# Graph network, edge stage: the message stays in its PSUM bank until its high and low parts are formed

## The diff under test

The two SBUF buffers `mf` go. VectorE writes the message over layer 2's result in its PSUM bank, and both parts are formed from there. The gate product of tile j, which writes the other half of the bank ahead of layer 2, now waits for the low part (`v_ml`) of tile j - 2, where it waited for its message (`v_mf`). ScalarE and VectorE form each part directly after its message; ahead of it they did the edge features and the following gate or message first.

```diff
-            mf = [alloc(ph, f"u_message{k}", [P, D]) for k in range(2)]
...
                     def gate(g, s, j):
-                        need(pe, v_mf, 4 * g + j - 1)
+                        need(pe, v_ml, 4 * g + j - 1)
...
                     def high_message(g, s, j):
                         act.wait_ge(v_mf, 4 * g + j + 1)
                         need(act, p_c, 2 * (g - 1))
-                        nc.scalar.copy(mg[s][0][:, j, :], mf[j % 2][:]).then_inc(a_mh, 1)
+                        nc.scalar.copy(mg[s][0][:, j, :], QB[j % 2][:, 0:D]).then_inc(a_mh, 1)
...
# ScalarE's body
                         gated(g, s, 0)
+                        high_message(g, s, 0)
                         if ahead:
                             edge_high(g + 1, 1 - s)
-                        gated(g, s, 1)
                         if not early(g, 1):
                             sums(g - 1, 1 - s, 1)
-                        high_message(g, s, 0)
-                        gated(g, s, 2)
-                        high_message(g, s, 1)
-                        gated(g, s, 3)
-                        high_message(g, s, 2)
-                        high_message(g, s, 3)
+                        for j in range(1, G):
+                            gated(g, s, j)
+                            high_message(g, s, j)
...
                     def message(g, s, j):
                         dve.wait_ge(a_g, 4 * g + j + 1)
-                        need(dve, v_ml, 4 * g + j - 1)
-                        nc.vector.tensor_tensor(mf[j % 2][:], QB[j % 2][:, 0:D], gs[j % 2][:], ALU.mult).then_inc(v_mf, 1)
+                        nc.vector.tensor_tensor(QB[j % 2][:, 0:D], QB[j % 2][:, 0:D], gs[j % 2][:], ALU.mult).then_inc(v_mf, 1)
 
                     def low_message(g, s, j):
                         dve.wait_ge(a_mh, 4 * g + j + 1)
-                        nc.vector.tensor_tensor(mg[s][1][:, j, :], mf[j % 2][:], mg[s][0][:, j, :].bitcast(f32),
+                        nc.vector.tensor_tensor(mg[s][1][:, j, :], QB[j % 2][:, 0:D], mg[s][0][:, j, :].bitcast(f32),
                                                 ALU.subtract).then_inc(v_ml, 1)
...
# VectorE's body
                         message(g, s, 0)
+                        low_message(g, s, 0)
                         if ahead:
                             edge_low(g + 1, 1 - s)
                         message(g, s, 1)
-                        low_message(g, s, 0)
+                        low_message(g, s, 1)
                         message(g, s, 2)
-                        low_message(g, s, 1)
+                        low_message(g, s, 2)
                         if not late(g, 2):
                             add_first(g + 2, s, i + 1)
                         message(g, s, 3)
-                        low_message(g, s, 2)
                         low_message(g, s, 3)
```

## The computation

```python
h = jnp.concatenate([n_embed[senders], n_embed[receivers]], axis=-1)   # senders = src, receivers = dst
h = jnp.tanh(h @ W0 + b0)       # 512 -> 406
h = jnp.tanh(h @ W1 + b1)       # 406 -> 323
h = h @ W2 + b2                 # 323 -> 256
h = h * (e_embed @ Wg)          # e_embed: 50000 x 128, the gate
return _segment_mean(h, senders, n_embed.shape[0])
```

## The kernel as it stood

| | |
|---|---|
| time, median of 3 | 4883.07 us (4877.47 to 4891.43) |
| profiled execution: its time, its span | 4887.73 us, 4886.0 us |
| busy share of the span: PE, DVE, ACT, POOL | 81%, 76%, 63%, 61% |
| busy in 3300 to 3700 us: PE, DVE, ACT, POOL | 373.00, 272.49, 284.71, 318.62 us |
| granted TensorE clock, 3300 to 3700 us | 0.99 |
| mean of one in 2900 to 4500 us: gate L1764 (ACT), message L1882 (DVE) | 479, 422 ns |
| high part L1770 (ACT), low part L1886 (DVE) | 404, 420 ns |
| edge high L1759 (ACT), edge low L1855 (DVE), sums L1776 (ACT) | 608, 680, 598 ns |
| ACT waits at L1770 for the message, 2900 to 4500 us | 264.0 us in 88 waits |
| DVE waits at L1822 for the gathers, 2900 to 4500 us | 250.5 us in 88 waits |

### Profiler output for the unedited kernel

How to read it: one execution, slowest core, us unless ns; L and a number is a source line. 1 busy time by engine, 2 the same in 40 slices (tenths; PEclk the granted TensorE clock), 3 DMA queues, 4 the chain that set the end, 5 groups by cost and what they waited for, 6 DMA issues and landing times. The chain is left out here.

```text
span 4886.0 us, 84218 instructions
## 1 busy us (share of the span) xinstructions
PE 3948.7 (81%) x23542; PEld 3285.1 (67%) x23542; DVE 3705.0 (76%) x11627; ACT 3096.0 (63%) x7157; POOL 2988.9 (61%) x2765
## 2 busy tenths in 40 slices
PE   5788888886777479999999799999999999999200
PEld 3466666664555379999999687777877777777200
DVE  6888888887888589898998476666666666666564
ACT  6866666654555256666666477677777777767575
POOL 1055555557777455555555377777777777777332
PEclk9999999998999789999999899999999999999655
DMA  4244444448776589999999766666666666666696
GB/s 105 50 155 156 153 153 154 157 131 194 204 210 201 174 300 369 354 367 351 366 370 357 235 147 152 149 151 153 151 153 150 153 151 152 148 153 151 201 408 256
DMA packets 717981, 1007.82 MB, mean 206 GB/s; under 512 B 186918, under 2 KB 591354, under 8 KB 704238
## 3 DMA queue, kind: packets, MB, share of 16 engines
q0 software_dynamic: 160768, 323.45, 28.9%
q10 hardware_dynamic: 245565, 375.01, 21.3%
q1 hardware_dynamic: 311309, 305.32, 19.9%
HBM read 572.02 MB, written 431.82 MB: 205 GB/s over the span
## 5 line engine op out<-in xcount | busy, mean ns | idle before, releaser
L1464 PE MATMUL bank<-w0r,n_x1T 128*128 128x406 f32 x4704 | 905.1, 351 | 33.5 <-ACT n_pa L1512 30.0
L1464 PEld LDWEIGHTS bank<-w0r,n_x1T 128*128 128x128 f32 x4704 | 869.6, 190 | 58.3 <-ACT n_pa L1512 56.0
L1608 POOL DMA_INDIRECT out_x<-u_sums,u_row x392 | 643.1, 1640 | 144.3 <-issue 117.1
L635 POOL DMA_INDIRECT DS<-payload,rank_int x392 | 391.1, 998 | 540.0 <-DVE rank_int L809 449.9
L1660 PE MATMUL bank<-u_h,w1r 128*108 128x512 f32 (+1 forms) x2646 | 685.4, 403 | 0.0
L1340 POOL DMA_INDIRECT n_cg<-CT,n_last x392 | 446.4, 1139 | 174.4 <-issue 95.2
L1660 PEld LDWEIGHTS bank<-u_h,w1r 128*108 128x108 f32 (+1 forms) x2646 | 440.7, 173 | 127.6
L1591 POOL DMA_INDIRECT u_pa<-PA,key_int x392 | 387.1, 988 | 167.1 <-issue 124.5
L889 POOL DMA_INDIRECT xg<-XP,ds x392 | 409.9, 1046 | 122.0 <-issue 118.3
L1660 PE MATMUL bank<-w2r,u_h 108*128 108x256 f32 x3528 | 479.5, 280 | 0.0
L1591 POOL DMA_INDIRECT u_pb<-PB,key_int x392 | 381.3, 973 | 119.4 <-issue 119.1
(11 more groups left out here) (316 smaller groups left out, 10010.3 us busy)
## 6 DMA issues: line engine op xcount, KB each, us to landing
PA<-n_pa ACTq DMA_DIRECT2D x98, 816.0 KB, 6.1
PB<-n_pb ACTq DMA_DIRECT2D x98, 812.0 KB, 8.8
XP<-xps ACTq DMA_DIRECT2D x98, 528.0 KB
CT<-ct ACTq DMA_DIRECT2D x98, 528.0 KB, 3.6
n_xp<-XP SPq DMA_DIRECT2D x98, 528.0 KB
xin<-in_x SPq DMA_DIRECT2D x97, 512.0 KB
n_x<-in_x SPq DMA_DIRECT2D x97, 512.0 KB, 9.8
out_x<-n_x ACTq DMA_DIRECT2D x97, 512.0 KB, 4.9
```

Source lines behind the costliest of these rows:

```text
L635: pool.indirect_dma_start(out=DS, out_offset=bass.IndirectOffsetOnAxis(ap=ri[s][:, j:j + 1], axis=0), in_=PD[:, g * G + j, :], in_offset=N ...
L1464: o = nc.tensor.matmul(acc, xT[s][p][:, k, e], w0r[q][:, 2 * half + k, :], start=(n == 0), stop=(n == len(terms) - 1))
L1608: pool.indirect_dma_start(out=out, out_offset=bass.IndirectOffsetOnAxis(ap=si[s][:, j:j + 1], axis=0), in_=yo[s][:, j, :], in_offset=None, ...
```

## Expected

GpSimd's indirect transfers were taken to set the edge network's pace, TensorE close behind; 1.55 us of delay less 1.33 of slack left 0.22 us x 98 groups = 22 us, so 4883 + 22 = about 4905 us, range 4882 to 4940.

## On the chip

The kernel needs nearly the same time, 0.19% less.

| | before | after |
|---|---|---|
| median of 30 runs | 4885.83 us (4876.58 to 4902.46) | 4878.25 us (4863.34 to 4892.92) |
| ratio to before | | 0.9981, 95% interval 0.9973 to 0.9990 |
| span of the profiled execution | 4886.0 us | 4871.7 us |
| busy in 3300 to 3700 us: PE, DVE, ACT, POOL | 373.00, 272.49, 284.71, 318.62 us | 378.03, 281.58, 289.08, 318.65 us |
| TensorE clock there | 0.99 | 1.00 |

The account below looks back on a forecast made before the run.

Parts of the forecast that it names:

- GpSimd's indirect transfers set the pace at 18.08 us a group: Edge network, 2900 to 4500 us: GpSimd idles for almost nothing but 0.3 us of issue per transfer; nothing there gets shorter.
- TensorE is held up by 0.55 us at gate product 2, 1.43 at gate product 3, 1.55 in all: Gate products wait for low parts: product 2 starts near 7.55, not 7.00; product 3 near 9.85, not 8.42; restarts added.
- Edge high, the sums copy and gate 1: ScalarE's work after gate product 2 starts, ahead of message 1: 0.60, 0.58 and 0.47 us, to about 8.47.
- the 0.06 us for each restart of the weight loads: TensorE restarting weight loads after two waits may cost some 0.06 us each, taking 1.43 to 1.55.
- TensorE's slack absorbs 1.33 us: TensorE idles 117.3 us in 88.5 groups, mostly for the sum of gathered rows; this absorbs 1.33 of the 1.55 us.
- Some 0.22 us a group remain: Delay left per group after TensorE's slack; over 98 groups 22 us, with little for the start and end.
- The other side: Added waits stay within TensorE's 1.33 us and GpSimd keeps the pace: 4884 us; within 0.3% was given 0.38.
- the gathers' jitter: Edge network with no slack left: jitter of the gathers argues for slower, to some 4940 us.

## Looking back

### Why the prediction was wrong

**What came out.** I forecast 4905 us, 0.4% slower, with a range from 4882 us; 4878.25 us were measured where the kernel before had 4885.83 (ratio 0.9981, 0.9973 to 0.9990).

**The main cause.** GpSimd's list of gathers and scatters takes 17.84 us a group undisturbed. In the kernel before it took 18.08, as VectorE's sums of gathered rows, which read two SBUF tensors, held up the transfers that began just after them; with a little from other VectorE instructions this was 0.24 us a group. Each first sum waited there for the gathers to land, so it fell again and again on the scatter that began at the same moment. The change makes TensorE's loop longer, from about 16.4 us without waits to 17.93, by a wait for the low part of a message. That is just over GpSimd's 17.84, so TensorE sets the pace, the gathers are in ahead of the sums (their waits fell from 250.5 us to none), and the sums stay at a place in GpSimd's list where they stretch one gather by 0.08 us. A group fell from 18.08 to 17.93 us.

This is shown most directly by the old kernel with nothing but thirteen useless matmuls in each group (TensorE's loop 17.91 us): it ran at 0.9983 (0.9969 to 0.9997) of before, with no wait for a gather and 1 transfer in 100 groups stretched by over 0.25 us. With twelve (17.80 us, just under GpSimd's 17.84) it ran at 1.0015, with 56. And it is shown on the change itself: with the new order, the message in SBUF and the old wait the ratio was 1.0021, with the later wait 0.9985. That TensorE's loop came out 0.09 us above GpSimd's list, and not below it or far above, was luck: nothing in the prediction aimed at it.

**Step by step.**
- *GpSimd's indirect transfers set the pace at 18.08 us a group, and nothing on GpSimd gets shorter, so there is no way to a gain.* This is the step that failed. GpSimd did set the pace, but 0.24 of its 18.08 us were scatters and gathers stretched by the sums: a scatter that began 0.05 to 0.26 us after the first sum took 1.89 to 2.10 us, the others beside it 1.58. A mean of 1646 ns for one kind of transfer hid two durations. The mean of the scatters fell to 1602 ns though no transfer was changed.
- *TensorE is held up by 0.55 us at gate product 2, 1.43 at gate product 3, 1.55 in all.* Near: 0.53, 1.34 and 1.46 us in one group's timeline, 0.45, 1.27 and 1.38 in the mean of all. Two of its terms do not stand as written. Edge high, the sums copy and gate 1 add up to 1.65 us, which gives 8.70 and not 8.47; in the timeline after the change they overlap at their edges and end 1.36 us after the high part (3513.15 less 3511.79). And the 0.06 us for each restart of the weight loads was worked out from no row; both gate products that waited took 0.62 us, where 0.52 stood before.
- *Of that, TensorE's slack absorbs 1.33 us, its idle time per group.* Mis-sized: 17.93 less 1.46 gives a loop of 16.47 us without waits, so the slack against 18.08 was 1.61 us. The kernel with eight useless matmuls gives 16.38 and 1.70: its loop took 17.34 us while no sum waited, and a matmul 0.12. The idle time in the profile understates the slack; where the rest is booked was not traced.
- *Some 0.22 us a group remain, 98 groups x 0.22 = 22 us slower.* With the true slack even my 1.55 us fits under the old 18.08 (16.47 + 1.55 = 18.02), and the remainder changes its sign: 17.93 is 0.15 us under 18.08.
- *The other side: the added waits fit in the slack and GpSimd keeps the pace, 4884 us.* They did fit, but GpSimd did not keep the pace at 18.08: it ran at 17.93 once the collisions went.
- *With no slack left, the gathers' jitter argues for more time.* The reverse: with TensorE in front, groups were even, 17.92 to 17.94 us in the mean of each eight; with GpSimd in front single groups went from 17.84 us to 18.4.

**What was not the cause.** The message's place in PSUM: put back to SBUF with the rest of the change kept, a group took 17.95 us and the ratio was 0.9985. Low parts read from PSUM did not free GpSimd in the old order either: with messages 2 and 3 in PSUM the kernel took 1.0068 of before, since the sums moved onto a gather. Nor was it the new order, which alone gave 1.0021, or TensorE's clock, which was 1.00 with twelve useless matmuls too. And moving the first sum off the scatters by putting message 3 ahead of it gave 1.0022, as other transfers were hit.

**What stays open.** Which path VectorE and GpSimd share was not tried by itself. The traces show with which instructions the stretch goes: in eleven kernels all 529 transfers that began 0.05 to 0.50 us into a 512-column VectorE instruction with two SBUF inputs were stretched, and none of 2094 begun so into one that reads PSUM. The Trainium skill (SBUF — State Buffer, Who interferes with whom) puts such contention down to a port pair that the two engines share, an exclusive lock. The trace agrees for a transfer that begins after the sum, and the hold that it shows is about 0.56 us (2.14 less 1.58) from the start of a sum of 0.69 us; a sum that began after a transfer was not held. Why four useless matmuls made stretched transfers rarer (29 in 100 groups against 46), with TensorE far from setting the pace, is open too.

### What to carry to other kernels

A gapless engine is not a fixed cost: look at the spread of its durations, not their mean, and where it has two values, look at what runs beside the long ones. Where two engines' loops are within 1% of each other, work out both without waits and without stretch; which of them leads can decide where everything else falls in time, and a small wait on the slack engine can pay. Such a gain hangs on 0.11 us a group here (twelve or thirteen useless matmuls on TensorE) and has to be measured again after every other change.

### What the runs showed of the hardware that I had not expected

- A VectorE sum of 128x512 with both inputs in SBUF holds back an indirect transfer of GpSimd that begins after it: 2.09 against 1.58 us for a scatter, 1.54 against 1.02 us for a gather. A 128x256 subtraction with two SBUF inputs does it too, until 0.30 us after its start. With the scatter 0.05 us ahead of the sum, the scatter took its 1.58 us and the sum its 0.69.
- The hold goes the other way too, for a copy: VectorE's copy of the reciprocals (128x4) took 0.15 to 0.16 us in 51 of 89 groups of before and 0.32 to 0.36 in the other 38, where it began during a gather and ended 0.01 to 0.02 us ahead of the gather's end. After the change all 89 are of the second kind. One begins there at 3501.27 and ends at 3501.62, where the gather beside it ends at 3501.63.
- Such holds can lock two loops together. In the kernel after TensorE's loop is 17.93 us and GpSimd's list 17.84; GpSimd waited at no semaphore that shows, and the gather that follows the scatters was stretched by the difference, 0.03 to 0.12 us: by 0.12 where it began 0.43 us into a sum, by 0.05 where it began 0.51 us in. So the list is held longer when it runs ahead. With TensorE's loop at 17.80 us, under GpSimd's list, the sums did not stay in place but moved across the transfers, 0.45 us a group. One gather of the kernel after, 0.50 us into the second sum:

```profile
3517.98 1.28 DVE L1818 TENSOR_TENSOR u_pb<-u_pb,u_pa 128x512 f32<-128x512 f32 x2
...
3518.48 1.06 POOL L1590 DMA_INDIRECT u_pa<-PA,key_int  x1 [0.31 <-issue]
```

- An extra 128x256 matmul in a running row cost 0.12 us, where a product of three has 0.52 us in the timeline: a third of such a row is not the price of one more.
- With long waits (the later wait without the new order, 22.19 us a group) TensorE's granted clock fell to a mean of 0.88: after waits of 1.81 and 1.36 us it was 0.64 in the 4.8 us that followed, and a layer 2 of nine matmuls took 2.12 us, not 1.23. So the waits cost more than their length.
